# Bias keys folded on TensorE, and narrow attentions with operands laid out by head, row and part

**Profiler page.** One profiled execution on the slowest core, in us unless ns is written; L12 is line 12 of the kernel. 1 busy time (PEld: TensorE's weight loads), 2 busy tenths in 40 slices (PEclk: granted clock), 3 DMA queues, 4 the chain that ended last, 5 costly groups with the idle time before them and its releaser, 6 DMA issues. The chain is left out here.

```text
span 1131.1 us, 17854 instructions
## 1 busy us (share of the span) xinstructions
PE 956.8 (85%) x6548; PEld 809.0 (72%) x6548; DVE 817.2 (72%) x1624; ACT 603.5 (53%) x1367; POOL 336.1 (30%) x325
## 2 busy tenths in 40 slices
PE   4888886569999999997899999998586898478958
PEld 3666665558888889887778989987475566465647
DVE  3377767976787878787578787877664787757865
ACT  2488873034555555553355555655424786257842
POOL 4255541441112222221111222200005454534520
PEclk8889997888999999998899999999788799688989
DMA  5984106140001111111000111000305930296120
GB/s 180 252 130 63 12 1 247 56 162 1 15 24 38 38 39 38 38 38 39 1 4 36 38 38 38 2 1 1 117 1 123 169 44 1 59 191 73 13 80 19
DMA packets 37810, 69.49 MB, mean 61 GB/s; under 512 B 7414, under 2 KB 23288, under 8 KB 35036
## 3 DMA queue, kind: packets, MB, share of 16 engines
q1 hardware_dynamic: 37724, 68.35, 24.7%
HBM read 57.31 MB, written 11.02 MB: 60 GB/s over the span
## 5 line engine op out<-in xcount | busy, mean ns | idle before, releaser
L1230 ACT CAST L1a_probsT_hi<-L1a_bank 128x512 fp32r<-128x512 f32 x128 | 68.8, 589 | 94.3 <-PE L1a_bank L1111 94.3
L1069 POOL TENSOR_SCALAR L1a_wo_hi<-L1a_stage 128x512 fp32r<-128x512 f32 x16 | 10.3, 646 | 363.2 <-PE L1a_sums L74 355.6
L1347 DVE TENSOR_REDUCE L1a_top<-L1a_scores 128x2 f32<-128x1024 f32 x64 | 78.2, 1222 | 36.1 <-PE L1a_scores L74 36.1
L1262 ACT ACTIVATE L1a_probs<-L1a_scores,L1a_neg_max 128x512 f32<-128x512 f32 x128 | 86.8, 684 | 30.6 <-DVE L1a_bias_shifted L1351 25.6
L1285 DVE TENSOR_TENSOR L1a_probsT_lo<-L1a_bank,L1a_probsT_hi 128x512 fp32r<-128x512 f32 x128 | 82.0, 682 | 0.1
L72 PE MATMUL L1a_bank<-L1a_probsT_hi,L1a_v_hi 128*128 128x256 f32 x256 | 73.2, 286 | 9.2 <-DVE L1a_probsT_lo L1285 9.2
L1232 ACT ACTIVATE L1a_attended_hi<-L1a_bank,L1a_cols 128x256 fp32r<-128x256 f32 x64 | 30.5, 476 | 90.4 <-PE L1a_bank L74 90.4
L72 PE MATMUL L1a_bank<-L1a_w_hi,ctxT_hi 128*128 128x256 f32 x256 | 76.5, 299 | 1.1 <-DVE latT_lo L1303 1.0
L74 PE MATMUL L1a_bank<-L1a_w_hi,ctxT_lo 128*128 128x256 f32 x256 | 73.7, 288 | 0.0
L73 PE MATMUL L1a_bank<-L1a_w_lo,ctxT_hi 128*128 128x256 f32 x256 | 73.6, 288 | 0.0
L390 POOL TENSOR_SCALAR L0a_probs<-L0a_probs,L0a_inverse 128x768 f32<-128x768 f32 x64 | 57.2, 906 | 52.9 <-DVE L0a_inverse L641 52.9
(11 more groups left out here) (409 smaller groups left out, 3160.8 us busy)
## 6 DMA issues: line engine op xcount, KB each, us to landing
L1a_stage<-in_L_w SPq DMA_DIRECT2D x15, 1024.0 KB, 4.8
L0m_fold_wq<-in_L_wq SPq DMA_DIRECT2D x2, 2048.0 KB, 19.8
L0a_k_stack<-L0a_k_dram SPq DMA_DIRECT2D x12, 192.0 KB
L0a_w_qkv<-L0a_k_dram SPq DMA_DIRECT2D x12, 192.0 KB
L0a_probs<-in_L_wo SPq DMA_DIRECT2D x1, 2048.0 KB, 9.7
L0a_probsT<-in_L_wo SPq DMA_DIRECT2D x1, 2048.0 KB, 11.2
L0m_stage<-in_L_wm SPq DMA_DIRECT2D x4, 512.0 KB, 5.8
L0m_fold_bias_k<-in_L_bias_k SPq DMA_DIRECT2D x2, 1024.0 KB, 15.4
```

Of the source, the lines that this page charges most:

```text
L1230: nc.scalar.copy(out, source).then_inc(ring.hi_done, 1)
L1262: nc.scalar.activation(probs[:, g % 2, qt, :], scores[:, qt, :], ACT.Exp, bias=neg_max[:, g % 2, qt:qt + 1], accum_out=row_sum[:, g % 2, q ...
L1347: link(nc.vector.tensor_reduce(top[:, :], scores[:, :, :], AX.X, ALU.max))
```

**Old kernel.**

| what | value |
|---|---|
| time, median of 3 (lowest to highest) | 1137.2 us (1136.54 to 1137.88) |
| profiled execution: its time, its span | 1132.89 us, 1131.1 us |
| TensorE busy, share of the span | 956.8 us, 85% |
| VectorE busy | 817.2 us, 72% |
| ScalarE busy | 603.5 us, 53% |
| GpSimd busy | 336.1 us, 30% |
| mean granted TensorE clock | 0.929 |
| DMA | 69.49 MB, mean 61 GB/s |

**Task.**

```python
def narrow(q_in, kv_in, mask):                 # L0, L2, L3; 16 heads of 16
    q, k, v = q_in @ wq + bq, kv_in @ wk + bk, kv_in @ wv + bv
    p = softmax(where(mask, q @ k.T * scale, -inf))
    return (p @ v) @ wo + bo
def wide(q_in, kv_in):                         # L1, twice; 16 heads of 128
    kh = concatenate([k, bias_k])              # one more key and value for all rows
    vh = concatenate([v, bias_v])
    return (softmax(q @ kh.T * scale) @ vh) @ wo + bo
# L0: kv_in = [context, latents], then mlp(rmsnorm(out)) + residual
# L1: wide twice, then an MLP; L2: narrow, gated; L3: narrow, then an MLP
```

**Change tried.**

- `BiasKeyFold`: the transposed `wq` (head columns in the partitions, 2 MB a layer) is loaded as it lies; VectorE spreads each bias key to one column of a zeroed 128x32 weight block, and 32 TensorE products of 128x32 by 128x256 give the rows of `folded`; four transposes turn them ahead of the last down product. GpSimd and VectorE neither multiply nor sum, and the 1 MB broadcasts of `bias_k` are gone.
- Narrow attentions, DRAM layout: Q and K lie in DRAM by octet, head, row and part (three parts each, one of them written twice), so that a stack half is one load of 48 partitions. A stack takes 6 loads where it took 14; an octet is written with 6 DMAs where it took 4; a key write no longer waits for the query's evacuation. The mask row is written and loaded on its own.
- Narrow attentions, order: `bias` and the mask are loaded right after the first weights, and the bias scaled and the mask made right after the first low part; `w_out` is split after the front; GpSimd's clears wait for the mask, and only the padding columns of `v` are cleared. The output products wait by batch for the last heads.
- L0a: the products with the wide output weights (`bias_values`) move from the front to behind the product V of unit 2, and their 4 MB are loaded to the places of `kT` and `latT` once the front is done.

```diff
@@ narrow_attention @@
-        q_dram = nc.dram_tensor(f"{name}_q_dram", [2, D, ROWS], F32).ap()
-        k_dram = nc.dram_tensor(f"{name}_k_dram", [2, D, B * nk], F32).ap()
+        q_dram = nc.dram_tensor(f"{name}_q_dram", [OCTETS, 8, DN, 3, Q], F32).ap()
+        k_dram = nc.dram_tensor(f"{name}_k_dram", [OCTETS, 8, DN, 3, nk], F32).ap()
+        Q_PARTS, K_PARTS = (0, 1, 0), (0, 0, 1)
...
+        BIAS_UNIT = 2
         for t in range(HEADS):
             if product_before(t) is not None:
                 order.append(("V", product_before(t), 0))
+                if cfg["bias_values"] and product_before(t) == BIAS_UNIT:
+                    order.append(("B", 0, 0))
...
                 if i == WEIGHTS[0]:
+                    sp.dma_start(bias[:, :], io[cfg["bias"]]).then_inc(bias_loaded, 16)
+                    sp.dma_start(mask_raw[:, :], io[cfg["mask"]]).then_inc(mask_loaded, 16)
...
             def write(o):
                 b, kt = divmod(o, KT)
-                ring.wait_evacuated(sp, max(front.index(("q", kt)), front.index(key_jobs[kt, b][-1])))
-                rows = slice(kt * P, (kt + 1) * P)
-                for part in range(2):
-                    for of, at, n, to in ((qT[part][:, kt, :], b * Q, Q, q_dram), (kT[part][:, kt, :], b * nk, nk, k_dram)):
-                        sp.dma_start(to[part, rows, at:at + n], raw(of[:, at:at + n])).then_inc(written[o], 16)
+                ring.wait_evacuated(sp, front.index(key_jobs[kt, b][-1]))
+                for c, part in enumerate(K_PARTS):
+                    heads = k_dram[o, :, :, c, :].rearrange("h r n -> (h r) n")
+                    sp.dma_start(heads, raw(kT[part][:, kt, b * nk:(b + 1) * nk])).then_inc(written[o], 16)
                 if o == 0:
                     sp.wait_ge(mask_ready, 1)
-                    sp.dma_start(mask_dram, raw(mask_row[:, :, :])).then_inc(written[o], 16)
+                    sp.dma_start(mask_dram, raw(mask_row[:, :, :])).then_inc(mask_written, 16)
+                ring.wait_evacuated(sp, front.index(("q", kt)))
+                for c, part in enumerate(Q_PARTS):
+                    heads = q_dram[o, :, :, c, :].rearrange("h r n -> (h r) n")
+                    sp.dma_start(heads, raw(qT[part][:, kt, b * Q:(b + 1) * Q])).then_inc(written[o], 16)
...
-                    for c, (kp, qp) in enumerate(((0, 0), (0, 1), (1, 0))):
-                        row = 64 * a + 16 * c
-                        for to, of, at, n in ((k_stack[r][row:row + 16, :, :], k_dram[kp], b * nk, nk),
-                                              (q_stack[r][row:row + 16, a:8:2, :], q_dram[qp], b * Q, Q)):
-                            heads = of[kt * P:(kt + 1) * P, at:at + n].rearrange("(t a r) n -> a r t n", a=2, r=DN)[a]
-                            sp.dma_start(raw(to), heads).then_inc(stack_loaded[r], 16)
                     row = 64 * a + 48
                     sp.dma_start(raw(k_stack[r][row:row + 1, :, :]),
                                  mask_dram[0:1, b:b + 1, :].broadcast_to([1, 4, nk])).then_inc(stack_loaded[r], 16)
-        stack_dmas = 14
+                sp.wait_ge(written[o], 96)
+                for a in range(2):
+                    rows = slice(64 * a, 64 * a + 48)
+                    sp.dma_start(raw(k_stack[r][rows, :, :]), k_dram[o, a:8:2, :, :, :].rearrange("t r c n -> (r c) t n")).then_inc(stack_loaded[r], 16)
+                    sp.dma_start(raw(q_stack[r][rows, a, :, :]), q_dram[o, a:8:2, :, :, :].rearrange("t r c n -> (r c) t n")).then_inc(stack_loaded[r], 16)
+                if o == 1 and cfg["bias_values"]:
+                    for other in range(2, OCTETS):
+                        sp.wait_ge(written[other], 96)
+                    sp.wait_ge(ring.full, u0)
...
+        stack_dmas = 6
...
             for t in range(RT):
-                job = o0 + t
+                job, own = o0 + t, quads * (t // 2 + 1) - 1
+                if t == 0:
+                    ring.wait_evacuated(pe, job_of["V", own, 0])
+                if t == 2:
+                    ring.wait_evacuated(pe, job_of["V", own - 1, 0])
                 ring.wait_bank(pe, job)
                 for quad in range(quads):
+                    if t == 2 and quad == quads - 1:
+                        ring.wait_evacuated(pe, job_of["V", own, 0])
...
@@ ScalarE and VectorE of narrow_attention @@
-            for n, i in enumerate(WEIGHTS):
+            for n, i in enumerate(WEIGHTS[:3]):
...
+                if n == 0:
+                    dve.wait_ge(bias_loaded, 16)
+                    nc.vector.tensor_scalar(bias[:, 0:2], bias[:, 0:2], cfg["scale"], None, ALU.mult).then_inc(bias_ready, 1)
+                    dve.wait_ge(mask_loaded, 16)
...
@@ mlp @@
+            if fold:
+                ring.wait_bank(pe, fold_job)
+                fold.multiply(nc, pe, ring.bank(fold_job)).then_inc(ring.full, 1)
             pe.wait_ge(w_lo, 8)
             for t in range(RT):
+                if fold and t == RT - 1:
+                    ring.wait_evacuated(pe, fold_job)
+                    ring.wait_bank(pe, turn_job)
+                    fold.turn(nc, ring.bank(turn_job), keep["ident"][:, :]).then_inc(ring.full, 1)
...
-                if fold and m >= FT - 2:
-                    fold.reduce(nc, dve, keep, *fold.pieces[m - FT + 2])
+                if fold and m == 2:
+                    fold.spread_keys(nc, dve)
...
@@ BiasKeyFold @@
-            on.tensor_tensor(self.wq[i][:, kt, :], self.wq[i][:, kt, :], self.bias_k[i][:, :],
-                             ALU.mult).then_inc(self.multiplied[i][kt], 1)
...
-        nc.vector.tensor_reduce(keep["folded"][:, i, kt, :], self.wq[i][:, kt, :].rearrange("p (h d) -> p h d", h=H),
-                                AX.X, ALU.add)
...
+    def spread_keys(self, nc, dve):
...
+                last = nc.vector.tensor_copy(self.spread[:, i, c:H:4, c], self.cols[i][:, 1, c:H:4])
...
+    def multiply(self, nc, pe, bank):
+        pe.wait_ge(self.ready, 1)
+        for i in range(2):
+            pe.wait_ge(self.loaded[i], 16)
+            for c in range(4):
+                for j in range(4):
+                    h = 4 * j + c
+                    last = nc.tensor.matmul(bank[32 * j:32 * j + 32, i * D:(i + 1) * D], self.spread[:, i, h, :],
+                                            self.wq[i][:, h, :], start=c == 0, stop=c == 3)
+        return last
```

More of the change, by code:

```diff
@@ L222, in narrow_attention @@
         qT = [q_parts[:, part, :, :] for part in range(2)]
+        kT_at = nc.sbuf_base
+        assert kT_at % 32 == 0
         kT = ph.hilo("kT", [P, KT, B * nk])
@@ L227, in narrow_attention @@
                    w_qkv[:, :, :, :].rearrange("p s i n -> p (s i n)")[:, 0:4 * nk].rearrange("p (t n) -> p t n", t=4)]
-        q_stack = [ph.sb(f"q_stack{i}", [P, 8, Q], F32R) for i in range(2)]
+        q_stack = [ph.sb(f"q_stack{i}", [P, 2, 4, Q], F32R) for i in range(2)]
         score_slots, probs_slots, small_slots = (4, 8, 8) if nk == S else (2, 6, 8)
@@ L238, in narrow_attention, with wide_wo @@
         if cfg["bias_values"]:
-            wide_wo = [t[:, at:at + H * D].rearrange("p (h n) -> p h n", h=H)
-                       for t, at in ((probs[:, :, :].rearrange("p s n -> p (s n)"), 0), (flat, 5 * 512 + B * S))]
+            wide_parts = [nc.alloc_sbuf_tensor_at(f"{name}_wide_wo{i}", [P, heads, D], F32, offset=at)
+                          for i, (heads, at) in enumerate(((2 * KT * B * nk // D, kT_at), (2 * KT * ROWS // D, keep["latT_at"])))]
+            wide_at = [(i, h) for i, part in enumerate(wide_parts) for h in range(part.shape[1])]
+            def wide_wo(at):
+                return wide_parts[wide_at[at][0]][:, wide_at[at][1], :]
             wide_cols = ph.sb("wide_cols", [P, 2, 4, H])
             spread = ph.sb("spread", [P, 2, H, 32])
-            wide_loaded, spread_clear, spread_ready = ph.sem("wide_loaded"), ph.sem("spread_clear"), ph.sem("spread_ready")
+            wide_loaded, cols_loaded, spread_clear, spread_ready = ph.sem("wide_loaded"), ph.sem("cols_loaded"), ph.sem("spread_clear"), ph.sem("spread_ready")
         mask_raw = flat[0:1, 5 * 512:5 * 512 + B * S].bitcast(cfg["mask_dtype"])[:, 0:B * S]
@@ L281, in narrow_attention @@
         v0 = len(front)
[L282 to L283 removed]
+        u0 = v0 + len(v_jobs)
         tj = 2 * nkt // 4
@@ L319, in _ @@
                 if i == WEIGHTS[0]:
+                    sp.dma_start(bias[:, :], io[cfg["bias"]]).then_inc(bias_loaded, 16)
+                    sp.dma_start(mask_raw[:, :], io[cfg["mask"]]).then_inc(mask_loaded, 16)
+                if i == WEIGHTS[1]:
                     if parts:
                         parts.load(sp, io)
-                    sp.dma_start(bias[:, :], io[cfg["bias"]]).then_inc(small_loaded, 16)
-                    sp.dma_start(mask_raw[:, :], io[cfg["mask"]]).then_inc(small_loaded, 16)
+                if i == WEIGHTS[2]:
                     sp.dma_start(gate[:, :], io[cfg["gate"]].partition_broadcast(P)).then_inc(small_loaded, 16)
```

(123 more changed lines are left out.)

41 lines of the change are left out of this document (20 added, 21 removed).

**After the run.** Change in run time: -3.0%.

The kernel after took 1102.99 us (median of 4 runs, 1100.52 to 1103.76), the kernel before in the same comparison 1136.87 us (4 runs): a ratio of 0.9703, 95% interval 0.9683 to 0.9722, so 33.9 us faster. The two profiled executions span 1131.1 and 1101.2 us, 29.9 us apart.

What follows compares the result with a forecast made beforehand. The prediction took all four places of the change to lie on the path, the stages being joined by barriers. Gains of 8 + 12 + 6 + 6 = 32 us, less about 2 us, gave 1107 us, range 1097 to 1119.

Steps and rivals of the forecast that it cites:

- L0m, the MLP with the fold: In L0m: without GpSimd products some 12 us go; new fold products and transposes cost time, leaving some 8 us gained.
- TensorE's waits for octet 0 in L2a and L3a: In L2a and L3a: six loads instead of 14 and earlier bias and key writes remove most of both waits, about 12 us.
- Less waiting for octet 1, and output products by batch: In L2a and L3a: both together add about 3 us for each of the two, 6 us.
- L0a: 6 us expected: In L0a: early bias ends the front's 4.63 us standstill; moving bias values gains little; 6 us with the stage's end.
- The way to a slower kernel that the forecast named: Narrow attentions and L0m: 18 writes delay octet 1, loads slow VectorE, fold only adds 4.5 us; about 1150 us; slower 0.02.

**Why the prediction was right or wrong.**

The forecast of 1107 us (1097 to 1119) held 1102.99 us, but that is in part luck: its terms were less exact than their sum. It had counted on 18 us in L2a and L3a, from less waiting for the stacks and an earlier output; these stages gave 19.6 us, of which over 5 us came from a wait that the forecast did not name, and L1a took back 5.2 us that it did not name either. In what follows the front of a narrow attention is its projections, up to the first scores, its heads are the rest, and an octet is the stacked Q and K of eight heads.

- **L0m, the MLP with the fold: 8 us expected, 9.0 measured; right, with its reason.** The step said that GpSimd's products slow VectorE and that the fold costs TensorE about 3.5 us instead. The products of the fold took 3.66 us. With the fold alone changed the kernel took 1126.83 us against 1136.8; with three GpSimd products added to the kernel after, it took 12.5 us more, and VectorE's low part 4.87 us in place of 0.69.
- **TensorE's waits for octet 0 in L2a and L3a: about 12 us expected, 5.7 measured. This step failed in size, and the first half of its reason failed with it.** They went from 7.5 to 3.7 and from 5.4 to 3.5 us. The first half of the reason was that six loads take SyncE less time than 14. They do, 1.9 us of issuing for the operand loads against 6.8, but with the old DRAM layout put back in the new order the kernel took 1100.89 us, no more than the 1102.99 us after: the 16 DMA engines were 0.96 busy while the stacks were loaded, under either layout, and in L2a the 18 writes of the new one held octet 1 back by 2.2 us where octet 0 came 1.1 us sooner. The second half, the earlier bias, held: with it late again the fronts of L2a and L3a took 2.3 and 1.9 us more.
- **Less waiting for octet 1, and output products by batch: 6 us expected.** The heads of L2a and L3a got 3.5 and 1.1 us shorter, together 4.6, but these stretches vary by 4 to 5 us between kernels with the same heads. What can be read are the terms: the waits for octet 1 fell by 0.1 and 1.1 us, and in L2a the time from the start of the last product of probabilities with V to that of the first output product fell from 1.5 us (958.2 to 959.7) to 0.3 us (940.0 to 940.3).
- **L0a: 6 us expected, 5.4 measured; the sum holds, one reason does not.** The front lost 8.2 us, and the heads, which took over the bias values, gave back 2.8. The step laid TensorE's 4.63 us of standing still to the bias coming late. In the kernel before, VectorE's bias step, 128x2 numbers, took 4.12 us beside GpSimd's clears; in a kernel with the bias as late as before and the clear of `v` half as large, it took 0.25 us and the wait did not come back. So it was the clear that held the front up. That is read from the traces: the two kernels differ in more than this, and none changed the size of the clear alone.
- **A term that was missed, on the gaining side: the norm of L3a.** The clears in GpSimd ran beside VectorE's four normalisations, which took 6.82 us; held until the mask was made, they left them 1.38 us, and TensorE's wait for them fell from 11.9 to 6.5 us. Taking that one hold away cost 6.2 us (1109.23 us), 4.4 of them in L3a's norm and front. This was in the trace before and was not read: the longest wait of that part of the trace, and four instructions of one form nearly five times as long as after.
- **A term that was missed, on the losing side: L1a, 5.2 us.** Its code did not change, but its four bias additions now meet a GpSimd split and take 6.62 us instead of 2.94. In all seven other kernels that were profiled one of these additions takes 3.63 or 3.64 us beside the split of 3.46 us, and L1a takes 579.7 to 581.9 us, against 576.2 before. So it was the kernel before in which the additions happened to run ahead of the split. That is argued from the traces; no kernel moved the split away.
- **The way to a slower kernel that the forecast named.** That the 18 writes hold up octet 1 was real and small: 2.3 us of wait in L2a after, against 0.1 us with the old layout. That the loads, and not GpSimd, slow VectorE in L0m was wrong: with the loads as after, three GpSimd products brought the slow casts and low parts back.

The main cause of the 33.9 us is work that no longer stands in VectorE's way or in a front: the fold moved off GpSimd (10.0 us alone), and the reordering of the narrow attentions (27.3 us alone, nothing measurable of it from the DRAM layout). Of the reordering, holding the clears is 6.2 us, and the early bias, with the output weights split late, some 3.5 us. With both undone and the fold as after the kernel still took 1112.69 us, 14.1 us less than with the fold alone (1126.83 us; 12.7 us by the ratios). The traces of these two, 20.2 us apart, have that rest in L0a's front (53.4 to 45.5 us, against 1.9 us more in its heads) and in the fronts and heads of L2a and L3a, 3.1 to 3.4 us each. In L0a's front two things went: 3.7 us of products for the bias values, and TensorE's wait of 5.2 us for the first keys, with the bias step of 5.33 us beside the clears that is 0.25 us once `v` is cleared by half; waiting for the stacks took 2.4 us of it back. How the rest divides among the key writes and mask loads ahead, the smaller clears and the output by batch was not tried and stays open.

**What to carry to other kernels.**

Before counting on fewer DMAs, look at how busy the DMA engines are between issue and landing: here they were at 0.97 before the change, and 4.9 us less of issuing moved the landing by about 1 us. Read GpSimd's timeline beside VectorE's, and hold GpSimd's preparations back until VectorE's chain on the path is past; an instruction at several times the length of its form elsewhere is the sign. Price a wait by the instruction that ends it: a step of 128x2 numbers that takes 4.12 us is not late but blocked, and moving it is then one cure and, by the traces, a smaller clear another. A stage whose code is untouched can still give back some of the gain, as L1a did, when two instructions that ran one after the other come to stand side by side.

**What the runs showed of the hardware.**

- One GpSimd instruction held up VectorE for its whole length: casts and two-input instructions of 0.43 and 0.69 us took 4.15 to 4.87 us beside products of 4.7 us.
- Clears, which read nothing, did so as well, but not to every form: beside them four normalisations of 128x256 took 5.94 us instead of 1.38, and the bias step of 128x2 1.25 us instead of 0.17 (in L0a before 4.12 us), while a low part with two inputs in SBUF took 0.67 us, its usual time. The Trainium skill, page "SBUF — State Buffer", section "Who interferes with whom", says so too: an instruction with two SBUF inputs contends with a GpSimd instruction that reads SBUF, not with one that only writes it, while `tensor_scalar` can enter a mode that contends. The trace agrees in both, 0.67 us and 5.94 us.
- 32 products of 128x32 weights by 256 columns of float32 took 3.66 us as 64 records, some 0.11 us a product.
